# An attention and mixture-of-experts kernel: the drain between its two stages in another order, and the last exponentials on GpSimd

## The edit

Two things are done. GpSimd computes the exponentials of the last two groups, each group by itself, as powers of a tile that is filled with e (`exp_late_gaps`); ScalarE's activation for them is taken out. And the lists of all four compute engines between the first stage and about the seventh block are put in another order: GpSimd's stores of the first subblocks and the scatters of group 14 are split and interleaved, group 14's weights are formed earlier on VectorE, group 15's routing is put behind block 6 on TensorE and VectorE, and the late tables begin one block later.

```diff
+        base_e = sb("base_e", [P, GT, 8])
...
+            nc.gpsimd.memset(base_e[:, :, :], math.e)
...
-            def scatter(d):
+            def exp_late_gaps(d):
+                pool.wait_ge(dv_norm, d + 1)
+                late = d - (GROUPS - 2)
+                nc.gpsimd.tensor_tensor(exp_late[:, late, :, :], base_e[:, :, :], gap_late[:, late, :, :],
+                                        ALU.pow).then_inc(pl_exp, 1)
+
+            def scatter(d, tiles=range(GT)):
...
             scatter(GROUPS - 4)
             scatter(GROUPS - 3)
+            store_lower(0, 1)
             inverse_std(GROUPS - 2)
-            store_lower(0, 4)
+            store_lower(1, 2)
+            exp_late_gaps(GROUPS - 2)
+            store_lower(2, 4)
+            scatter(GROUPS - 2, range(2))
             inverse_std(GROUPS - 1)
-            store_lower(4, 14)
-            scatter(GROUPS - 2)
+            scatter(GROUPS - 2, range(2, GT))
+            store_lower(4, 6)
+            exp_late_gaps(GROUPS - 1)
+            store_lower(6, 8)
             scatter(GROUPS - 1)
-            store_lower(14, SUBS)
+            store_lower(8, SUBS)
...                                            # ScalarE
             attention_out(GROUPS - 1)
+            silu(0, 3)
             round_x(0, 4)
             weights_in(0, 4)
-            step(0, 3)
             act.wait_ge(dv_norm, GROUPS - 1)
             rows_out(GROUPS - 2)
+            round_x(0, 5)
+            weights_in(0, 5)
             step(0, 4)
             step(0, 5)
+            step(0, 6)
             act.wait_ge(dv_norm, GROUPS)
             rows_out(GROUPS - 1)
-            step(0, 6)
-            nc.scalar.activation(exp_late[:, :, :, :], gap_late[:, :, :, :], ACT.Exp).then_inc(ac_exp8, 1)
...                                            # VectorE
-                if tables and 0 <= 2 * (j - 6) < LATE_STEPS:
-                    late_step(2 * (j - 6))
+                if tables and 0 <= 2 * (j - 7) < LATE_STEPS:
+                    late_step(2 * (j - 7))
...
             def late_weights(d):
+                dve.wait_ge(pl_exp, d - (GROUPS - 2) + 1)
                 dve.wait_ge(dv_pay, d)
...
             weigh_lower(0)
+            xT_copy(0, 3)
+            variance(d - 1)
+            gate_up(0, 2)
             largest(c - 1)
             choose(c - 1)
-            xT_copy(0, 3)
-            gate_up(0, 2)
             weigh_lower(1)
+            shift_and_gaps(d - 1, gap_late[:, 0, :, :])
+            xT_copy(0, 4)
             take_places(c - 1)
-            xT_copy(0, 4)
-            variance(d - 1)
             gate_up(0, 3)
             pick_slots(c - 1)
             weigh_lower(2)
             xT_copy(0, 5)
+            late_weights(d - 1)
             residual(c)
-            shift_and_gaps(d - 1, gap_late[:, 0, :, :])
...
             weigh_lower(4)
+            lower_step(6, True)
             shift_and_gaps(d, gap_late[:, 1, :, :])
             take_places(c)
             pick_slots(c)
-            lower_step(6, True)
             lower_step(7, True)
-            dve.wait_ge(ac_exp8, GROUPS - 1)
-            late_weights(d - 1)
+            late_weights(d)
             lower_step(8, True)
-            late_weights(d)
...                                            # TensorE
+            down(0, 2, experts.pop((0, 2)))
             places(GROUPS - 2)
-            down(0, 2, experts.pop((0, 2)))
-            output_rows(GROUPS - 1)
             xT_blk(0, 5)
             expert_of(0, 5)
+            output_rows(GROUPS - 1)
             step(0, 4)
             step(0, 5)
+            step(0, 6)
             places(GROUPS - 1)
-            for j in range(6, BLOCKS):
+            for j in range(7, BLOCKS):
                 step(0, j)
```

More of the change, by code:

```diff
@@ L388, in moe_kernel @@
         dv_sum, dv_wd, dv_wd2, dv_w1, dv_pay = (sem(n) for n in ("dv_sum", "dv_wd", "dv_wd2", "dv_w1", "dv_pay"))
-        dv_share = sem("dv_share")
+        dv_share, pl_exp = sem("dv_share"), sem("pl_exp")
         dv_place, dv_pick, dv_slot = (sem(n) for n in ("dv_place", "dv_pick", "dv_slot"))
@@ L646, in scatter @@
                 pool.wait_ge(ac_rows, d + 1)
-                for t in range(GT):
+                for t in tiles:
                     pool.indirect_dma_start(
@@ L1376, in lower_step @@
                     gate_up(0, j)
-                if tables and 0 <= 2 * (j - 6) < LATE_STEPS:
-                    late_step(2 * (j - 6))
+                if tables and 0 <= 2 * (j - 7) < LATE_STEPS:
+                    late_step(2 * (j - 7))
                 if j + LEAD < BLOCKS:
                     xT_copy(0, j + LEAD)
-                if tables and 0 <= 2 * (j - 6) + 1 < LATE_STEPS:
-                    late_step(2 * (j - 6) + 1)
+                if tables and 0 <= 2 * (j - 7) + 1 < LATE_STEPS:
+                    late_step(2 * (j - 7) + 1)
                 for b in downs(j):
```

## What the kernel has to compute

```python
x = L0_attn_x
x = _layernorm(x + _L0_attn_ref(x, Wq, bq, Wk, bk, Wv, bv, Wo, bo, R), axis=-1)
x = _layernorm(x + _L0_ffn_ref(x, router_w, w13, w2), axis=-1)

def _L0_ffn_ref(x, router_w, w13, w2):
    ...
    logits = jnp.einsum('bsh,eh->bse', x, router_w)
    probs = jax.nn.softmax(logits, axis=-1)
    weights, indices = jax.lax.top_k(probs, K)          # K = 2
    weights = weights / (weights.sum(axis=-1, keepdims=True) + 1e-06)
    h13 = jnp.einsum('bsh,ehi->bsei', x, w13)
    gate, up = jnp.split(h13, 2, axis=-1)
    h = jax.nn.silu(gate) * up
    y = jnp.einsum('bsei,eih->bseh', h, w2)
    ...
    return (y_sel * weights[..., None]).sum(axis=2)
```

## Baseline

| what | before |
|---|---|
| time, median of 3 runs | 407.57 us (406.64 to 407.99) |
| the profiled execution's own time | 408.54 us |
| span of the profile | 406.8 us |
| TensorE (PE) busy | 359.0 us, 88% |
| VectorE (DVE) busy | 320.0 us, 79% |
| ScalarE (ACT) busy | 304.3 us, 75% |
| GpSimd (POOL) busy | 226.5 us, 56% |
| indirect stores of the first visit (L668) | 40 of 960 ns and 30 of 965 ns |
| scatters (L648) | 64, mean 1059 ns |
| power of -1/2 on GpSimd (L641, 128x4) | 16, mean 1064 ns |

### Profiler output for the unedited kernel

How to read it: one execution, slowest core, us unless ns; L and a number is a source line. 1 busy time by engine, 2 the same in 40 slices (tenths; PEclk the granted TensorE clock), 3 DMA queues, 4 the chain that set the end, 5 groups by cost and what they waited for, 6 DMA issues and landing times.

```text
span 406.8 us, 9678 instructions
## 1 busy us (share of the span) xinstructions
PE 359.0 (88%) x2624; PEld 319.1 (78%) x2624; DVE 320.0 (79%) x1647; ACT 304.3 (75%) x682; POOL 226.5 (56%) x251
## 2 busy tenths in 40 slices
PE   3898999999999999998689899999989999999800
PEld 3677888888888878798588799988889999978600
DVE  3666999999999999886768666655599999999940
ACT  3587888888888878895687588475689999887710
POOL 5000255555555554554667777777533757777771
PEclk9999999999999999999699899999999999999955
DMA  8494521211211215510272866335669554111110
GB/s 245 148 313 180 148 62 45 66 63 60 62 54 53 60 54 119 143 42 29 79 206 82 236 163 170 108 107 131 227 199 319 164 140 126 54 55 52 39 40 0
DMA packets 39970, 47.25 MB, mean 116 GB/s; under 512 B 5667, under 2 KB 35238, under 8 KB 39664
## 3 DMA queue, kind: packets, MB, share of 16 engines
q1 hardware_dynamic: 32272, 28.80, 25.5%
q0 software_dynamic: 7648, 17.85, 12.6%
HBM read 26.18 MB, written 20.84 MB: 116 GB/s over the span
## 4 chain that ended last, share of the span: by engine, by line
PE 32%; DVE 31%; ACT 14%; issue 7%; DMA 6%; POOL 5%; SPq 3%; POOLq 0%; ACTq 0%; DVEq 0%
PE bank L1579 9%; PE bank L1778 7%; PE bank L1542 3%; PE bank L1586 3%; DMA x_in<-in_x 2%; DVE attn L1053 2%; DVE idx L1027 2%; DVE resid L974 2%; ACT w_s L902 2%; PE bank L1563 2%; PE bank L1685 2%; SPq L494 2%; ACT q_sq L735 2%; DVE zrec L1050 2%; DVE k_sq_lo L1089 2%
## 5 line engine op out<-in xcount | busy, mean ns | idle before, releaser
L648 POOL DMA_INDIRECT lower_rows<-rows_now x64 | 67.8, 1059 | 59.4 <-ACT rows_now L714 41.0
L689 POOL DMA_INDIRECT out<-w_s,to_token x70 | 68.5, 978 | 37.6 <-ACT w_s L902 21.7
L1579 PE MATMUL bank<-blk_xT_hi,xT_hi 128*128 128x256 f32 x208 | 63.9, 307 | 1.0 <-DVE blk_xT_lo L945 0.7
L845 ACT ACTIVATE silu_g<-bank 128x512 f32<-128x512 f32 (+1 forms) x88 | 44.6, 507 | 21.2 <-PE bank L1586 14.5
L1778 PE MATMUL bank<-w_s,hidden 128*128 x416 | 57.8, 283 | 2.6 <-DVE blk_in L1370 1.2
L1579 PE MATMUL bank<-blk_xT_hi,xT_lo 128*128 128x256 f32 x208 | 59.3, 285 | 0.0
L1579 PE MATMUL bank<-blk_xT_lo,xT_hi 128*128 128x256 f32 x208 | 59.2, 285 | 0.0
L1778 PEld LDWEIGHTS bank<-w_s,hidden 128*128 128x128 f32 x416 | 52.1, 197 | 5.0 <-issue 4.6
L1360 DVE TENSOR_TENSOR hidden<-silu_g,bank 128x512 f32<-128x512 f32 x52 | 35.6, 685 | 23.3 <-PE bank L1579 13.9
L641 POOL TENSOR_TENSOR rstd<-var_eps,minus_half 128x4 f32<-128x4 f32 x16 | 17.0, 1064 | 51.4 <-DVE var_eps L963 47.5
L668 POOL DMA_INDIRECT upper_rows<-x_all x40 | 38.4, 960 | 12.2 <-issue 9.1
(11 more groups left out here) (270 smaller groups left out, 1013.2 us busy)
## 6 DMA issues: line engine op xcount, KB each, us to landing
x_in<-in_x SPq DMA_DIRECT2D x16, 256.0 KB, 2.9
x_all<-in_x SPq DMA_DIRECT2D x16, 256.0 KB, 5.4
blk_in<-upper_rows SPq DMA_DIRECT2D x13, 260.0 KB, 4.9
x_all<-upper_rows SPq DMA_DIRECT2D x13, 260.0 KB
w_s<-in_w SPq DMA_DIRECT2D x1, 2048.0 KB, 10.6
blk_in<-lower_rows SPq DMA_DIRECT2D x14, 132.0 KB, 3.2
x_all<-upper_rows SPq DMA_DIRECT2D x14, 130.0 KB
upper_rows<-fill_upper SPq DMA_DIRECT2D x13, 130.0 KB, 3.7
```

The source lines that it names most:

```text
L648: pool.indirect_dma_start(out=lower_rows[:, :], out_offset=bass.IndirectOffsetOnAxis(ap=rows_now[:, d % 2, t, SLOT_NOW:SLOT_NOW + 1].bitca ...
L689: pool.indirect_dma_start(out=out_rows_v[:, :], out_offset=bass.IndirectOffsetOnAxis(ap=to_token[:, s:s + 1], axis=0), in_=out_rows[:, s % ...
L845: nc.scalar.activation(silu_g[:, p, 0:wide], B[GATE_BANKS[p]][:, 0:wide], ACT.Silu).then_inc(d_silu, 1)
L1579: mm = nc.tensor.matmul(B[bank][:, c * PAIR:(c + 1) * PAIR], weights[:, p, cols], rows[:, p, :], start=(n == 0), stop=(n == 2))
```

## Timing with the edit

Run time went up by 0.82%.

The changed kernel takes 410.5 us (408.3 to 411.96, median of 4 runs) against 407.11 us of the kernel before (4 runs): ratio 1.0082, 95% interval 1.0053 to 1.0111. It is slower by 0.8%. Run once more beside other kernels it took 410.88 us against 406.09 us, ratio 1.0103 (1.0072 to 1.0134).

What follows compares the result with a forecast made beforehand. GpSimd's unbroken run of indirect DMAs was taken as the bound up to the second visit. Starting it earlier gave 407.6 - 3 = 404.6 us, and a few tenths back made 404.8 us, between 401.5 and 411.5 us.

Steps and rivals of the forecast that it cites:

- GpSimd is the bound there: From the end of routing to the second visit's start: GpSimd issues 66 indirect DMAs, 0.30 us between them, and bounds the kernel.
- the power's size: GpSimd's list before the last scatters: a power takes 2 to 3 us, estimated from 1.04 us for 128x4.
- the last group's scatters at 206 us: Start of GpSimd's unbroken run: the last scatters begin at 206 us instead of 208.87 us.
- A second size: GpSimd's unbroken run can start earlier in the new order, which takes 3 us off GpSimd's end.
- Group 15's gaps: On VectorE, before the second power: put at about 200 us, as TensorE and VectorE no longer wait for each other there.
- what held the weights before: ScalarE before the change: exponentials come after two table loads' worth of work; gaps stand at 198.95 us, last payload at 212.86 us.
- the scatters finish some 10 us earlier: GpSimd's scatters before the first late load: they end some 10 us earlier, which should remove TensorE's wait for it.
- the 1.83 us wait for the first late load: TensorE's wait at 227.70 us in the first visit: it should go.
- give nothing at the end: Start of the second visit: TensorE arrives earlier but waits longer for GpSimd's last store, so nothing is gained.
- perhaps a slower clock: Behind TensorE's longer wait at the second visit: the clock may be slower; no size of its own given.
- way to the slower side: GpSimd's powers: time goes with elements, 8.3 us each, twice, less about 4 us of idle; chance of slower 0.32.
- price of 413 us: Kernel time on the slower side: about 413 us, if GpSimd's two powers cost 8.3 us each less about 4 us idle.

## Looking back

### Why the prediction was wrong

The forecast was 404.8 us, 2.8 us faster; measured were 410.5 us, and the change is slower by 0.8% (0.5 to 1.1), within the forecast's range of 401.5 to 411.5 us but on the other side of the time before. The main cause: the two powers of e take 5.46 us each on GpSimd, which issues indirect DMAs without a gap from the drain to the end of the first visit and so sets when the second visit's blocks can be loaded. Its last store is issued 3.2 us later than before, counted from the same scatter (that of group 13, at 177.35 us before and 175.89 us after), and the time follows it.

That GpSimd is the bound there was right. Five kernels with other lists bear it out. With the powers cut to one column of eight the last store moved by -2.0 us and the median by -1.7 us; with the powers computed but not waited for, +2.9 and +2.8 us; with the new order and ScalarE's exponentials, -0.3 and -0.4 us; with the powers in the old order, +9.5 and +10.3 us. One more power of 5.45 us in the kernel before, read by nobody and placed at 253 us, far behind the drain, moved them by +5.0 and +4.9 us. The changed kernel itself had +3.2 and +3.4 us.

The step that failed is the power's size: the forecast put 2 to 3 us for it in its sum, an estimate from the 1.04 us of one over 128x4. It measured 5.46 us over 128x32. The forecast put the last group's scatters at 206 us, 28.7 us after those of group 13 began; they began at 34.4 us, 5.7 us later. With the powers cut to one column of eight (1.05 us each, the other seven exponentials left out) and the same order of the lists they began at 29.6 us, so 4.8 of the 5.7 us come with the powers' length, and the kernel took 405.04 us against 406.71 us before. So the new order with cheap powers does gain, and the powers' length turns that gain into a loss. If the time grows evenly with the columns, the two sizes 128x4 and 128x32 give about 0.16 us for each column and 0.4 us fixed; the forecast had only the first size, from which anything between 1 and 8.3 us could be had, and its 2 to 3 us was a guess.

The Trainium skill, GPSIMD Engine Reference, section 3.1, gives 4497 ns for an add of two tensors with 2048 columns; an estimate from that page is 2.2 ns a column. That price must not be carried over to a power: by the two lengths measured here a column costs some seventy times that.

A second size was off as well. Even with powers of 1.05 us, shorter than the forecast had them, the last scatters came 1.0 us later than forecast and the last store only 2.0 us earlier than before, not 3. Group 15's gaps, put at 22.7 us after the scatter of group 13, stood at 23.5 us there, and at 24.9 us in the changed kernel (before 21.6 us): the new order doesn't bring them forward. GpSimd then waited 2.29, 1.02 and 1.43 us for VectorE's deviations and weights, so the list had nearly run up against what it waits for. With the exponentials left on ScalarE in the new order the waits for weights were 3.56 and 3.91 us and the kernel took 406.33 us against 406.71 us, no measurable difference.

The forecast also said what held the weights before: two table loads on ScalarE ahead of the exponentials. The trace of before has one ahead of them and one behind:
```profile
204.96 0.26 ACT L886 ACTIVATE exp_late<-gap_late 128x64 f32<-128x64 f32 x1
205.24 1.28 ACT L845 ACT_TABLE_LOAD   x1
```
The exponentials stood at 205.22 us. The second load held up the Silu for which VectorE waited 2.76 us until 207.16 us, in front of the weights in its list.

The forecast had the scatters finish some 10 us earlier, which would take away the 1.83 us wait for the first late load, and this was to give nothing at the end. They finished 4.8 us earlier (counted from the same scatter), and the load was issued 4.8 us earlier. The wait is gone, but not by that alone: TensorE had already waited 2.50 us for VectorE at 210 us. With the powers computed but not waited for, that wait was gone, and TensorE waited 2.23 us for the first late load instead. With the powers cut to one column neither wait appeared. That being earlier gives nothing was right: in the changed kernel TensorE ended the first visit 5.1 us earlier and then waited 4.80 us for the second visit's first block. The forecast of "perhaps a slower clock" behind that wait was right too; the granted clock was 0.50 from 285 to 290 us, against 1.00 before. With the powers computed but not waited for the same low clock was followed by another 1.23 us of waiting, so there it cost nothing. In a second profile of the changed kernel a wait of 2.75 us for the seventh block was followed by another fall, to 0.76 on average from 300 to 305 us, and this one cost 1.6 us.

The forecast's way to the slower side was a power whose time goes with its elements, 8.3 us each. The direction is what happened, with 5.46 us each: more than five times the time for eight times the columns. Its price of 413 us doesn't follow from its own terms: 407.6 us plus twice 8.3 us less 4 us is 420.2 us. The same sum with the measured 5.46 us gives 414.5 us, 4 us above the changed kernel. With the powers in the old order the kernel took 417.02 us, so the new order did take back part of their price.

VectorE's waits for the powers (1.38 and 2.62 us) and TensorE's behind them (2.50 us) look like the price on the chain of waits, where the powers stand with 5.47 us each. They are at most a small part of it: with the powers computed but not waited for, the kernel still took 409.53 us against 406.71 us.

One thing stays open. In the first pair of profiles the part behind the scatter of group 13 is only 1.3 us longer after the change, while the medians differ by 3.4 us. The profiled execution of before was 1.4 us above its kernel's median, that of after 2.2 us below. The difference sits between the last store, issued at 291.14 us before and 292.85 us after, and the load that waits for it. SyncE's queue, before and after:
```profile
297.39 7.28 SPq L545 DMA_DIRECT2D x_all<-upper_rows  x10
```
```profile
297.02 7.37 SPq L546 DMA_DIRECT2D x_all<-upper_rows  x10
```
From the store to the load 6.25 us passed before and 4.17 us after, in the other six profiles 4.4 to 5.7 us. From the load to the end of the span it was 109.4 us before and 109.6 us after. Why the stretch between store and load varies, no run shows.

### What to carry to other kernels

Before work is moved to an engine whose busy share is low, count the instructions of its list between two joins, with the gaps between them: GpSimd was busy 56% of the span and still had no free time in 83 us, since 0.30 us of issue follows each 0.96 us DMA. A time known at one small size doesn't tell how much of it is fixed and how much goes with the columns; one instruction at the new size, placed where nobody reads it, prices both it and the engine's slack. And an engine that gets ahead of such a list only waits longer behind it: TensorE was 5.1 us earlier and waited 4.80 us.

### What the runs showed of the hardware that was not expected

- A power with tensor operands on GpSimd takes 1.05 us for 128x4 and 5.46 us for 128x32, in every profile within 0.05 us.
- The length of a wait alone didn't tell whether TensorE's clock fell. A wait of 1.83 us in the kernel before was followed by a granted clock of 0.79 (225 to 230 us), one of 2.12 us at the same place in the kernel with one power more left it at 1.00. In two profiles of the changed kernel, waits of 2.50 and 2.44 us at one and the same place were followed by 1.00 and 0.66 (210 to 215 us). A wait of 2.75 us was followed by 0.76 and cost 1.6 us; one of 1.23 us, in the kernel whose powers nobody waited for, left it at 1.00.
- The load that waits for the last indirect store was issued 4.2 to 6.3 us after that store's issue began, in eight profiles with the same instructions at that place. For the first late load behind the last scatter it was 4.7 us before and after the change.
